# Exchanging the DMA issues of ScalarE and SyncE in the edge stage of a graph network kernel

## The edit

SyncE now issues RELB and A18 (a quad again once the first PE sum that read it is done); ScalarE issues the attribute rows, for the next quad, behind its ReLU, and reads the four registers of that quad just before.

```diff
@@ SyncE
-            sp.wait_ge(regs_in, 96)
             sp.wait_ge(acc_ready, 3)
-            with sp.Fori(0, BODIES) as i:
-                first = registers(ENG.SP, start_row, i, EDGES - P)
+            sp.wait_ge(rel_out, 16)
+            sp.wait_ge(at_out, 16 * PARTS)
+            def load_quad(step, q):
+
+                sp.dma_start(RELB[:, q, :], rel_tab[:, bass.ds(step * P, QUAD * P)].broadcast_to([P, QUAD * P])).then_inc(relb_in[q], 16)
+                sp.dma_start(A18[0:KA, q, :].rearrange("k (u e) -> k u e", e=P),
+                              at_tab[bass.ds(step, QUAD), :, :].rearrange("u k e -> k u e")).then_inc(a18_in[q], 16)
+
+            for q in range(QUADS):
+                load_quad(q * QUAD, q)
+            with sp.Fori(0, BODIES - 1) as i:
                 for q in range(QUADS):
-
-                    sp.wait_ge(slots_free, i * U + (q + 1) * QUAD)
-                    for u in range(q * QUAD, (q + 1) * QUAD):
-                        sp.dma_start(HE[:, u, F:2 * F], attr128[bass.ds(first[u], P), :]).then_inc(attr_in[q], 16)
+                    sp.wait_ge(pre_ps, i * QUADS + (q + 1))
+                    load_quad(i * U + (q + QUADS) * QUAD, q)
@@ ScalarE
-            def load_quad(step, q):
...
+            def attr_rows(i, q):
+
+                first = registers(ENG.Activation, start_row, i, EDGES - P, -q * QUAD, QUAD)
+                act.wait_ge(slots_free, i * U + (q + 1) * QUAD)
+                for u in range(QUAD):
+                    act.dma_start(HE[:, q * QUAD + u, F:2 * F], attr128[bass.ds(first[u], P), :]).then_inc(attr_in[q], 16)
 
             def act_quad(i, q, more):
...
                 act.activation(HE[:, q * QUAD:(q + 1) * QUAD, 0:F], PS[q % 2][:, :].rearrange("p (u f) -> p u f", f=F), ACT.Relu).then_inc(relu_done, 1)
-                if more:
-                    load_quad(i * U + (q + QUADS) * QUAD, q)
+                if q + 1 < QUADS:
+                    attr_rows(i, q + 1)
+                elif more:
+                    attr_rows(i + 1, 0)
...
             act.wait_ge(acc_ready, 3)
-            act.wait_ge(rel_out, 16)
-            act.wait_ge(at_out, 16 * PARTS)
-            for q in range(QUADS):
-                load_quad(q * QUAD, q)
+            act.wait_ge(regs_in, 96)
+            attr_rows(0, 0)
             with act.Fori(0, BODIES - 1) as i:
```

More of the change, by code:

```diff
@@ L833, in stage @@
                 act.activation(IDX[:, q, :], SRC[:, bass.ds(col, QUAD)], ACT.Copy).then_inc(staged, 1)
-            def load_quad(step, q):
-                act.dma_start(RELB[:, q, :], rel_tab[:, bass.ds(step * P, QUAD * P)].broadcast_to([P, QUAD * P])).then_inc(relb_in[q], 16)
-                act.dma_start(A18[0:KA, q, :].rearrange("k (u e) -> k u e", e=P),
-                              at_tab[bass.ds(step, QUAD), :, :].rearrange("u k e -> k u e")).then_inc(a18_in[q], 16)
+            def attr_rows(i, q):
[3 more added lines that the diff above has]
+                    act.dma_start(HE[:, q * QUAD + u, F:2 * F], attr128[bass.ds(first[u], P), :]).then_inc(attr_in[q], 16)
             def act_quad(i, q, more):
```

## The computation

```python
msg_in = jnp.concatenate([x[src], x[dst], edge_attr], axis=-1)
msgs = jnp.maximum(msg_in @ mW1 + mb1, 0.0) @ mW2 + mb2
agg = jax.ops.segment_sum(msgs, dst, num_segments=num_nodes)
```

```python
msg = h[src] + h_edge_attr
agg = jax.ops.segment_sum(msg, dst, num_segments=n)
```

## Baseline

| | |
|---|---|
| time, median of 3 runs | 5633.02 us (5632.65 to 5633.7) |
| the profiled execution | 5628.65 us, span 5626.8 us |
| PE busy | 4927.7 us (88%) |
| VectorE busy | 3169.9 us (56%) |
| ScalarE busy | 1754.7 us (31%) |
| GpSimd busy | 2087.9 us (37%), of it the 1,664 edge gathers 1614.3 us |
| granted TensorE clock, mean | 0.957 |
| DMA | 943.57 MB, 168 GB/s over the span; in the edge stage some 133 GB/s |

### Profiler output for the unedited kernel

The page is one execution under the profiler, slowest core; times in us unless marked ns, Lnnn a source line. Parts: engine busy times, 40 slices in busy tenths (PEclk is TensorE's granted clock), DMA queues, the critical chain, the costliest instruction groups (busy, mean ns, idle before and its releaser), DMA issues.

```text
span 5626.8 us, 138988 instructions
## 1 busy us (share of the span) xinstructions
PE 4927.7 (88%) x42810; PEld 4202.1 (75%) x42810; DVE 3169.9 (56%) x9378; ACT 1754.7 (31%) x3785; POOL 2087.9 (37%) x2575
## 2 busy tenths in 40 slices
PE   1899999998788888888888888659998999999998
PEld 1799999998677777777777777459996666666665
DVE  7899999996555555555555555630003444444444
ACT  2555555555111111111111111210001444445445
POOL 6211111111777777777777777000000111111000
PEclk8999999999999999999999999879998999999999
DMA  6344444444555555555555555037775554554554
GB/s 169 148 205 200 191 191 205 205 200 166 135 130 133 132 133 132 131 132 133 133 134 131 133 132 132 9 137 296 291 291 187 187 183 177 188 183 178 188 183 160
DMA packets 464597, 943.57 MB, mean 168 GB/s; under 512 B 107346, under 2 KB 395970, under 8 KB 426898
## 3 DMA queue, kind: packets, MB, share of 16 engines
q1 hardware_dynamic: 307586, 751.13, 36.3%
q0 software_dynamic: 58304, 121.69, 8.9%
q10 hardware_dynamic: 98640, 69.90, 5.0%
HBM read 691.90 MB, written 250.56 MB: 167 GB/s over the span
## 4 chain that ended last, share of the span: by engine, by line
PE 65%; POOL 11%; issue 10%; DVE 4%; DMA 4%; ACT 3%; DVEq 2%; ACTq 0%; POOLq 0%; SPq 0%
PE ps L1132 20%; POOL BIG L695 10%; PE ps L965 10%; PE ps L987 10%; PE ps L950 7%; PE ps L1065 4%; PE ps L1075 4%; PE ps L1063 4%; DMA BIG<-table,IDX 3%; PE ps L948 2%; DVEq L378 2%; PE ps L1064 1%; ACT ACC L805 1%; PE ps L1019 1%; PE ps L1110 1%
## 5 line engine op out<-in xcount | busy, mean ns | idle before, releaser
L695 POOL DMA_INDIRECT BIG<-table,IDX x1664 | 1614.3, 970 | 535.8 <-issue 470.7
L1481 DVE TENSOR_TENSOR ACC<-ACC,ps 128x257 f32 x1664 | 702.5, 422 | 571.5 <-PE ps L1075 550.8
L1063 PE MATMUL ps<-T,BIG 128*128 x3328 | 706.8, 296 | 321.8 <-DMA BIG<-table,IDX 207.1
L1063 PEld LDWEIGHTS ps<-T,BIG 128*128 128x128 f32 x3328 | 554.7, 204 | 422.8 <-issue 412.2
L1075 PE MATMUL ps<-BIG 128*128 128x257 f32 x3328 | 813.1, 387 | 0.0
L1065 PE MATMUL ps<-BIG,ident 128*128 128x128 f32 x3328 | 786.1, 320 | 0.0
L965 PE MATMUL ps<-H,ACC 128*128 128x128 f32 x4802 | 690.5, 284 | 0.0
L1075 PEld LDWEIGHTS ps<-BIG 128*128 128x128 f32 x3328 | 619.3, 197 | 75.2 <-DVE ACC L1481 0.3
L833 ACT ACTIVATE IDX<-SRC 128x4 int32 (+1 forms) x416 | 85.1, 205 | 1825.0 <-PE ps L1065 1797.3
L950 PE MATMUL ps<-T,BIG 128*128 128x98 bf16 x9408 | 632.7, 206 | 0.0
L948 PE MATMUL ps<-BIG 128*128 128x98 bf16 x3136 | 569.2, 207 | 70.3 <-ACT ACC L805 53.3
(11 more groups left out here) (233 smaller groups left out, 6325.6 us busy)
## 6 DMA issues: line engine op xcount, KB each, us to landing
weight_mat<-ACC SPq DMA_DIRECT2D x49, 3136.0 KB, 9.3
BIG<-weight_mat SPq DMA_DIRECT2D x49, 3136.0 KB, 10.2
BIG<-count_mat SPq DMA_DIRECT2D x73, 1568.0 KB, 6.5
REL_WT<-count_mat SPq DMA_DIRECT2D x72, 1568.0 KB, 6.6
BIG<-in_edge_attr SPq DMA_DIRECT2D x1664, 64.0 KB
count_mat<-BIG SPq DMA_DIRECT2D x49, 1568.0 KB, 12.8
BIG<-rel_tab ACTq DMA_DIRECT2D x416, 128.0 KB
BIG<-table,IDX POOLq DMA_INDIRECT x1664
```

Of the source, the lines that this page charges most:

```text
L695: pool.indirect_dma_start(G[:, q * QUAD + u, :], None, tables[1], bass.IndirectOffsetOnAxis(ap=IDX[:, q, u:u + 1], axis=0)).then_inc(gathe ...
L1063: pe.matmul(to, DT[:, q % 2, u * P:(u + 1) * P], T1[:, b[q * QUAD + u], :], start=True, stop=False)
L1481: dve.tensor_tensor(to, to, PS[4 + u][:, 0:2 * F + 1], ALU.add).then_inc(slots_free, 1)
```

## On the chip

Change in run time: +1.1%.

The changed kernel took 5689.87 us (median of 6 runs, 5685.86 to 5704.19); the kernel before took 5632.83 us beside it (6 runs, 5631.42 to 5635.32). The ratio is 1.0106, 95% interval 1.0093 to 1.0119: 57 us slower. The profiled execution of the changed kernel was the fastest of its eight, 5670.29 us with a span of 5668.5 us, so its trace shows 42 of the 57 us.

The account below looks back on a forecast made before the run. The prediction took GpSimd's gathers, 5.1 us a quad, to bound the edge stage; a 1 or 2 us loss at the end and as much won at the start summed to 0, giving 5633 us, 8 times in 10 between 5622 and 5655 us.

Parts of the forecast that it names:

- The gathers set the pace: Edge stage: GpSimd's gathers, one per 1.277 us or 5.1 us a quad, bound it, with no wait of its own to lose.
- bytes and busy times stayed: Row loads and gathers: four loads per quad move to ScalarE, two back; bytes, gathers and indices stay the same.
- ScalarE's quad fits: ScalarE per quad: 3.4 us for first-issue delay, four registers and four issues, instead of 1.1 us; below 5.1 us.
- The step that failed: Attribute rows: wanted some 10 us after the index copy, issue about 3.4 us, leaving 6 us for landing.
- Four registers were priced at 0.9 us: ScalarE's register reads: about 0.23 us each, from VectorE's 3.61 us pause for 16 registers.
- PE is busy 521.50 of 600 us: PE in the edge stage: busy 521.50 and 505.16 of 600 us, so it has room.
- runs four quads ahead of its gathers, so a small delay reaches no gather: ScalarE's index copy: keeps its place ahead of the loads, four quads before its gathers; small delays cost nothing.
- The prediction's way to slower: ScalarE: four registers cost 3.61 us like 16, so 6.05 us per quad, 6028 us; chance of slower 0.20.

## Looking back

### Why the prediction was wrong

In what follows a quad is four steps of 128 edges, a body of the loop is four quads, and the rows are the 128-wide attribute rows, four loads of 64 KB a quad.

**What was right.** The gathers set the pace before the change; bytes and busy times stayed; and ScalarE's quad fits. Its index copies run late at times, but when the rows were issued two quads ahead, with the same work on ScalarE, the kernel took 5633.43 us against 5629.63 us, ratio 1.0007 (0.9997 to 1.0017).

**The step that failed.** The prediction put the wait for the rows at nothing: it held that they "are wanted two quads after the copy, some 10 us; issue takes about 3.4 us, which leaves 6 us for landing". Both numbers were off: wanted after 5.6 us instead of 10, landed 6.8 us after the copy (the third quad's, median).

- *When the rows are wanted.* Two quads at the mean pace of 5.1 us are 10 us. But PE does not run at the mean pace. Inside a body it catches up, at 3.96 us a quad (in the changed kernel the median from the second quad to the third and from the third to the fourth), and rests at the body's end. Its queue, too, reaches a wait before its engine reaches the work: where the rows are there, it passes the wait for the third quad's rows about 0.4 us after the start of the fourth quad's first weight load. Counted from ScalarE's index copy (2.7 us after the start of the second quad's first weight load, where ScalarE is free), that is 2 x 3.96 + 0.4 - 2.7 = 5.6 us.
- *When they come.* Four registers were priced at 0.9 us, a quarter of VectorE's pause for 16. The trace has two reads for each such group, one of the table's pointer (1.23 us on average, up to 2.85) and one of the values (0.72 us for four): 1.95 us. The first issue thus came 2.3 us after the copy instead of some 1.15, the fourth about 1.5 us later, and the landing 2.0 to 3.1 us behind the start of the fourth (medians of the four quads of a body). For the third quad this makes 6.8 us. There was no slack left. Measured from their quad's first product (the start of its weight load), the third quad's rows landed 4.25 us ahead of it before the change and 5.92 us after it with the change.

The Trainium skill ("Runtime: NRT & Kernel Launch", section "Instruction fetch mechanics") puts a register load at about 200 ns per register. By that rule four cost an estimated 0.8 us, near the prediction's 0.9 us. The values' read of four agrees with it (0.72 us), that of 16 took less (2.0 to 2.4 us, 0.12 to 0.15 us each); the pointer's read, 1.23 us, comes on top.

**What late rows cost, and why it was not seen.** The reduction itself waited for them only 6.7 us in the whole kernel. The cost is behind it. PE's queue works in order, and after the third quad's wait it still has to read 16 registers for the next body (some 3.5 us) before it can start that body. This read is hidden under PE's last products only if it starts in time. At 64 of 101 body ends it started right behind the landing; those ends took 7.64 us, the others 6.37 us, as before. On average PE's four quads of a body grew from 20.4 to 20.8 us, beside 16 x (0.97 + 0.30) = 20.3 us that GpSimd needs for 16 gathers, and PE began to hold the gathers through the index copy: 36 gaps, 38.9 us, of 41.7 us by which the profiled span grew. So "PE is busy 521.50 of 600 us" was read as room anywhere in the body, where most of it lay at its end, behind a wait that the change moved. Another step of the prediction failed with it, that the index copy "runs four quads ahead of its gathers, so a small delay reaches no gather": this held only while PE kept up; once PE's sums were late, GpSimd had used the four quads up and waited for the copy, up to 3.2 us.

**A collision that lateness brings about.** At 19 of the 64 late ends PE's read of the pointer took 2.15 us on average, where it took 1.22 us at the other 45; all 19 ran beside a pointer read of ScalarE's for over 0.5 us. Those 19 ends took 8.40 us, the other 45 took 7.32, and 23.7 of the 38.9 us of excess gaps follow the 19. With early rows the collision is gone (rows two quads ahead: no pointer read of PE above 1.6 us), or does no harm (ScalarE's reads added to the kernel before: 16 such reads, ends of 7.64 us, 1.7 us of excess gaps in all). So it goes with dearer late ends and is no cause by itself; how much of the 57 us is its was not measured apart.

**The main cause, shown from both sides.** The loss comes from attribute rows that land too late for PE's queue, 5.92 us behind their quad's first product instead of 4.25 us ahead of it. With the rows alone made late in the kernel before (SyncE waits for the quad's own first sum), it took 5894.13 against 5629.63 us, ratio 1.0466. With the rows alone made earlier in the changed kernel (two quads ahead), it was back at 5633.43 us; without the register reads ahead of them (addresses worked out from the loop count), at 5631.37 us, ratio 1.0004 (0.9995 to 1.0014). ScalarE's register reads alone, added to the kernel before, cost nothing: 5625.94 us, ratio 0.9993 (0.9983 to 1.0003).

**The counter-way named.** The prediction's way to slower was ScalarE over the pace, 6.05 us a quad and 6028 us. The reads were indeed dearer than assumed, but ScalarE stayed at about 4.1 us a quad (1.95 us of reads, 2.0 us of issues), under the pace; its time mattered only as the rows' delay.

**The clock.** Of the 36 gaps 30 stood at the start of a quad, and all 30 came behind a quad whose sums ran, at least in part, at the 1.2 GHz level. At 37 body ends PE's products had paused over 3 us, and all 37 were followed by that level; before the change there were 6 such ends, 4 of them so followed. But the level also followed shorter pauses: the stage entered it 61 times, against 62 before the change. What grew is its length, 5.4 us on average instead of 3.8: 327 us in all, against 236 us before and 200 us with the rows two quads ahead. So the longer rests probably cost a second time, through the clock. How the 57 us divide between rests and clock was not measured apart, and the 15 us that the profiled execution does not show were not traced either; the trace gives only its mean granted clock, 0.949, where the other executions had 0.941 to 0.943.

### What to carry to other kernels

When a load moves to another queue, price its deadline and not only its issue: take the consumer's fastest stretch, not its mean pace, and count what its queue still has to do behind the wait. An engine's idle share is room only where it lies; here it lay at the loop's end, over the register reads. If an issue has to stand behind work on a shared queue, issue it one buffer further ahead: one quad more brought this kernel back to 5633.43 us, within noise of the kernel before.

### What the runs showed of the hardware

- Reading registers from a table in memory by a loop index took two reads in a row: a pointer, 1.1 to 1.2 us, then the values, 0.7 us for 4 and 2.0 to 2.4 us for 16. So a group of four took 1.95 us on ScalarE, a group of 16 took 3.1 us on SyncE and 3.6 us on VectorE.
- Such reads slow each other across engines. With ScalarE's reads added to the kernel before, VectorE's pointer read rose from 1.22 to 1.46 us on average (a tenth of them above 2.35 instead of 1.36 us) and PE's from 1.18 to 1.35 us. In the changed kernel PE's 19 pointer reads above 1.6 us (2.15 us on average) all overlapped one of ScalarE's by over 0.5 us, but 17 others that overlapped one as long stayed under 1.6 us.
- An issue of a 64 KB load took 0.50 us on ScalarE's queue and 0.52 us on SyncE's (medians). From the start of a quad's last issue to its landing the medians were 2.2 to 2.7 us in the three kernels with the rows on ScalarE's queue and 2.4 to 3.1 us in the three with them on SyncE's: no price for the queue.
